# An mLSTM and FFN kernel: the first group without its empty state, the last without the state nobody reads

## The edit

In group 0 the product of `qw` and `state` is left out, with the weighting that makes `qw` and the fading of the state; the GpSimd only raises the counters that others wait for. In group 7 the weighting of keys, the state product, the fading and the addition to the state are left out. Groups 1 to 6 are as they were.

```diff
+        def first(g):
+            return isinstance(g, int) and g == 0
+        def final(g):
+            return isinstance(g, int) and g == NG - 1
...
                     dst = AT[:, k // 2, VW * (k % 2):VW * (k % 2 + 1)]
-                    nc.tensor.matmul(dst, CT[:, r, :], vext[:, b, k, :], start=True, stop=False)
-                    last = nc.tensor.matmul(dst, qw[:, r, :], state[:, r, :], start=False, stop=True)
+                    last = nc.tensor.matmul(dst, CT[:, r, :], vext[:, b, k, :], start=True, stop=first(g))
+                    if not first(g):
+                        last = nc.tensor.matmul(dst, qw[:, r, :], state[:, r, :], start=False, stop=True)
                 last.then_inc(num_done, 1)
...
             def state_step(g, b):
-                if absent(g):
+                if absent(g) or final(g):
                     passed["at"] += 1
                     return
...
             def state_update(g, b):
-                if absent(g):
+                if absent(g) or final(g):
                     return
...
                 pool.wait_ge(bc_in[b], bc_in_at)
+                if first(g):
+                    pool.sem_inc(qw_ready, 1)
+                    return
                 pool.wait_ge(tp_out, tp_out_at)
...
             def weigh_keys(g, b):
-                if absent(g):
+                if absent(g) or final(g):
                     return
...
             def fade_state(g, b):
-                if absent(g):
+                if absent(g) or final(g):
+                    return
+                if first(g):
+                    pool.sem_inc(st_faded, 1)
                     return
                 num_done_at, = values(pool, g * 4 + (b + 1))
                 pool.wait_ge(num_done, num_done_at)
```

## The program it belongs to

```python
log_D = fg_mat + ig[..., None, :]              # fg_mat: differences of the summed log forget gates, lower triangle
max_log_D = jnp.max(log_D, axis=-1, keepdims=True)
D = jnp.exp(log_D - max_log_D)
qk = jnp.einsum('bnsd,bntd->bnst', qh, kh) / jnp.sqrt(jnp.float32(DH))
C = qk * D
normalizer = jnp.maximum(jnp.abs(C.sum(-1, keepdims=True)), jnp.exp(-max_log_D))
h = jnp.einsum('bnst,bntd->bnsd', C / (normalizer + EPS_BACKEND), vh)
...
x = x + _L0_xattn_ref(_layernorm(x, axis=-1), ctx_1024, ctx_1024, ...)
x = x + _L0_ffn_ref(_layernorm(x, axis=-1), L0_ffn_w_gate, L0_ffn_w_up, L0_ffn_w_down)
# ffn: bitlinear(silu(bitlinear(x, w_gate)) * bitlinear(x, w_up), w_down), weights to -1, 0, 1, activations to 8 bits
```

## Where the time went without the edit

| | |
|---|---|
| median of 3 runs | 669.63 us (666.18 to 672.85) |
| profiled execution, its time | 671.53 us |
| its span | 669.4 us |
| mean granted TensorE clock | 0.967 |
| busy share TensorE, VectorE, ScalarE, GpSimd | 87%, 82%, 71%, 47% |

### One profiled run, no edit

One profiled execution on the slowest core, in us unless ns is written; L12 is line 12 of the kernel. 1 busy time (PEld: TensorE's weight loads), 2 busy tenths in 40 slices (PEclk: granted clock), 3 DMA queues, 4 the chain that ended last, 5 costly groups with the idle time before them and its releaser, 6 DMA issues. The chain is left out here.

```text
span 669.4 us, 12808 instructions
## 1 busy us (share of the span) xinstructions
PE 579.8 (87%) x3630; PEld 376.8 (56%) x3630; DVE 550.0 (82%) x1446; ACT 476.1 (71%) x716; POOL 315.1 (47%) x491
## 2 busy tenths in 40 slices
PE   0834575889999999999999999999999998999996
PEld 0824464556655666476556656665556664556442
DVE  3149777888989998998899898989898899889863
ACT  1878676467967886688858786879678876755753
POOL 1013637635464645554663566454646456354200
PEclk9999766889999999999999999999999999899999
DMA  8944632201126202530242123411160041000001
GB/s 329 363 134 151 251 110 108 83 0 49 28 78 209 68 0 81 174 94 30 79 171 80 47 79 97 154 47 36 71 222 33 0 158 61 20 1 17 32 16 48
DMA packets 34209, 63.76 MB, mean 95 GB/s; under 512 B 2688, under 2 KB 19200, under 8 KB 31616
## 3 DMA queue, kind: packets, MB, share of 16 engines
q1 hardware_dynamic: 33600, 62.92, 27.3%
q10 hardware_dynamic: 576, 0.44, 0.4%
HBM read 54.84 MB, written 8.52 MB: 95 GB/s over the span
## 5 line engine op out<-in xcount | busy, mean ns | idle before, releaser
L564 PE MATMUL GU<-WQ,xqT 128*128 128x512 bf16 x1024 | 242.3, 384 | 6.3 <-DVE FF L1175 6.3
L564 PEld LDWEIGHTS GU<-WQ,xqT 128*128 128x128 bf16 x1024 | 97.9, 99 | 110.3 <-issue 10.2
L594 PE MATMUL ACC<-WQ,FF 128*128 128x512 bf16 x512 | 115.8, 379 | 2.2 <-ACT FF L820 2.2
L801 ACT ACTIVATE FF<-GU,cgu 128x512 f32<-128x512 f32 x128 | 86.4, 687 | 22.0 <-PE GU L564 19.6
L1175 DVE TENSOR_TENSOR FF<-FF,GU 128x512 f32<-128x512 f32 x128 | 85.1, 680 | 14.6 <-ACT FF L801 11.6
L594 PEld LDWEIGHTS ACC<-WQ,FF 128*128 128x128 bf16 x512 | 49.5, 98 | 58.2 <-ACT FF L820 2.6
L809 ACT ACTIVATE FF<-FF,magic,hs 128x1024 f32<-128x1024 f32 x64 | 79.0, 1239 | 3.1 <-DVE hs L1206 3.1
L767 ACT ACTIVATE work<-AT,pb 128x128 f32<-128x128 f32 x128 | 47.9, 452 | 16.7 <-POOL pb L1468 16.3
L512 PE MATMUL AT<-vext,CT 128*128 128x129 f32 x256 | 54.1, 295 | 4.8 <-ACT gate_parts L705 3.8
L1454 POOL TENSOR_SCALAR pb<-den 128x4 f32<-128x4 f32 x32 | 7.0, 218 | 101.9 <-DVE den L1113 101.9
L513 PE MATMUL AT<-state,qw 128*128 128x129 f32 x256 | 52.4, 289 | 0.0
(11 more groups left out here) (117 smaller groups left out, 1237.3 us busy)
## 6 DMA issues: line engine op xcount, KB each, us to landing
bc<-gate_rows SPq DMA_DIRECT2D x32, 512.0 KB, 6.2
xin<-in_x SPq DMA_DIRECT2D x32, 256.0 KB, 2.8
kT<-in_ctx_t SPq DMA_DIRECT2D x8, 1024.0 KB, 5.0
vext<-in_ctx SPq DMA_DIRECT2D x32, 256.0 KB, 3.5
out<-FF SPq DMA_DIRECT2D x32, 256.0 KB, 2.5
WQ<-in_w_gate SPq DMA_DIRECT2D x4, 1024.0 KB, 12.9
FF<-in_w_up SPq DMA_DIRECT2D x4, 1024.0 KB, 14.6
FF<-in_w_down SPq DMA_DIRECT2D x4, 1024.0 KB, 4.6
```

The costliest lines, as they stand in the source:

```text
L564: last = nc.tensor.matmul(dst, xqT[:, b, P * k:P * (k + 1)], w[:, k, 512 * j:512 * (j + 1)], start=(k == 0), stop=(k == KC - 1))
L594: last = nc.tensor.matmul(ACC[:, :], hT[:, b % 2, P * k:P * (k + 1)], WD[:, k, :], start=(k == 0), stop=(k == JT - 1))
L801: nc.scalar.activation(sg[:, j % 2, :], GU[:, 2 * (j % 2), :], ACT.Silu, scale=cgu[:, b, 0:1]).then_inc(silu_done, 1)
```

## Forecast, written ahead of the run

TensorE was taken to bound the last group, and the chain holding the AT banks to count in the first, with TensorE at half clock. 3.2 us plus about 2.4 us made 5.6 us off 669.63: 664 us, range 658.5 to 669.

## Measured

The changed kernel took 658.77 us (median of 4 runs, 657.15 to 662.51) beside 670.72 us for the kernel before (a fourth run has joined its three). The two medians are 11.95 us apart. Here it gives 10.6 us, about twice the forecast 5.6 us.

A forecast was written before the change was run, and what follows sets the result against it.

The forecast's parts named there:

- the last group's term: Last group: leaving out the state products on TensorE was to give 3.2 us in sum.
- the first group's too small: First group: leaving out the product with the empty state was to give about 2.4 us in sum.
- within 1%: Whole kernel: the outcome that the time changes by no more than 1%, given a chance of 0.58.
- should give 2.8 us: Last group's dense part: three of four state products, 0.92 us each, no idle time before them, to give 2.8 us.
- The fourth product: Last group: the earlier state product, followed by a short wait for VectorE, was given 0.4 us.
- the first two batches give nothing: First group, first two batches: gain mostly swallowed as ScalarE is at weight scaling; counted as nothing.
- the weighting and fading ran beside other work: First group, GpSimd: fading and weighting ran beside other work, so leaving them out gives nothing.
- one row, that of the second batch: First group: ScalarE at weight scaling until 96.67 reads the sums only at 96.68, right when the product ended.
- the third batch's product pass on 1.7 us: First group, third batch: gate product starts behind the numerators, so leaving out the product should pass on 1.7 us.
- The fourth batch's 0.9 us: First group, fourth batch: adds 0.9 us before transposes wait for quantized rows; other waits may take a part.
- the strongest way to the other side: TensorE's clock before about 110 us: full clock some 7 us later, costing about 4 us; time about 671 us.
- swallowed: First group, first two batches: the product's gain mostly lost behind ScalarE's weight scaling, so given nothing.

The follow-up runs named there:

- a kernel that does the same work there as the one before: Only the last group's state product, weighting of keys, fading and addition left out of the kernel before, first group unchanged; 666.73 us, ratio 0.9952.

## Review

### Why the prediction was right in its direction and range, and wrong in its sizes

**What caused the gain.** Mainly the first group's part (no product with the empty state, no weighting of queries and no fading): alone it made the kernel 4.8 us faster (665.29 us, ratio 0.9929), and its halves give more together than each by itself. With the product with the empty state left out alone the kernel took 668.47 us (ratio 0.9985, 1.0 us), with the weighting and fading on GpSimd left out alone 669.01 us (0.9995, 0.3 us), and neither is told apart from no change. In the traces, up to the first group's fourth numerators, leaving out the product alone brought 1.4 us, the weighting and fading alone 1.5 and all of it 3.9, counted from the first transpose and against a kernel that does the same work there as the one before; so up to 1 us is the pair effect. Another 1.0 to 1.2 us came ahead of the first transpose, for a reason that stays open. The last group's part (no state product and nothing that goes with it) alone gave 666.73 us (ratio 0.9952), and both parts in a repeat 662.94 us (0.9887), 7.6 us; the first measurement of the same kernel had shown 10.6 us.

**Time and range.** The forecast was 664 us in a range of 658.5 to 669; measured were 658.77 us, just inside, and 662.94 us in the repeat. The direction was right. That the time fell inside the range is in part luck: the last group's term was too large and the first group's too small. The chance of over 1% faster had been put at 0.37, with "within 1%" the likelier; both measurements were over 1%.

**Last group: right bound, term too large by the trace.** The forecast took TensorE as what bounds the kernel there, with no idle time before its state products, and counted 3.2 us of the 3.7 that were removed. From the last group's first numerators to the end the kernel took 94.25 us before, 92.95 with this part alone and 92.68 with both: 1.3 to 1.6 us, although TensorE's busy time there fell by 3.36 us. At one place TensorE now waits 2.25 us for VectorE's multiplication where it had waited 1.21, at two others 0.46 and 0.63 us for ScalarE where it had not waited. The step that failed is "should give 2.8 us" for the three state products without idle time before them: the stretch that holds them, from the last group's second numerators to the end, became 0.9 us shorter (79.87 before, 79.02 and 78.96 after). The fourth product, put at 0.4 us, gave 0.4 to 0.7. No idle time before an instruction says that TensorE was late, and not by how much; the next engine stood right behind. The measured time of that part alone, 3.2 us, agrees with the forecast but its interval of 1.3 to 5.1 us holds 1.5 as well, so the time cannot decide between the two and the smaller size rests on the traces.

**First group, first batch: the step that failed.** The forecast let the first two batches give nothing and said that the weighting and fading ran beside other work. For the second batch that was right: ScalarE reads the sums only when its weight scaling ends, with or without the product, and the next numerators came at most 0.2 us closer. For the first batch ScalarE had stood idle for 1.98 us before the sums. VectorE was the other half: two of its weight roundings took 1.3 to 1.7 and 1.6 us beside the weighting on GpSimd, and 1.23 and 0.69 us without it; a later one took 1.41 us with it and 0.69 without. So two delays ended side by side ahead of the first batch's statistics. With the product alone left out VectorE was still at its rounding; with the weighting alone left out it waited 0.87 us for the sums. Counted from the first transpose, the statistics came 0.4 us sooner than in the kernel before without the product, 1.3 us without the weighting and fading, and 2.2 us without any of them. Against a second kernel that does the same work there these are 0.0, 0.9 and 1.9 us, so the product alone may have given nothing. The forecast took one row, that of the second batch, for both, and priced GpSimd by its own path and not by what it does to VectorE. The Trainium skill, "GPSIMD Engine Reference", section 1 "Specifications", says that GpSimd shares its SBUF interfaces with VectorE and contends with instructions of VectorE in a two-port mode or with two SBUF inputs; the stretched roundings agree with that, though no run shows in which mode they ran.

**First group, third and fourth batch: right path, the product's terms too large and the fading missed.** The forecast had the third batch's product pass on 1.7 us through the chain that holds the PSUM banks `AT`, which serve numerators and state products in turn. From the start of its numerators to the gate product it took 3.55 us before (110.57 - 107.02) and 1.85 after (105.30 - 103.45), so the 1.7 us were free at that point. From the third to the fourth numerators it took 10.89 us with the first part alone; before it was 14.13, and 12.88 in the kernel with only the last group's part, which does the same work there. The two differ by 8 gate matmuls at half clock (3.23 us against 1.89), so 12.88 is the better measure and the gain is 2.0 us. It splits: with the product alone left out it took 11.55 us, so 1.3 us are the product's; with the weighting and fading alone left out 12.22, so 0.7 us are theirs. The fourth batch's 0.9 us are not seen: from its numerators to the second group's it took 28.59 us without the product and 28.47 with it, both with 8 gate matmuls at half clock in part (3.10 and 2.92 us). The fading, priced at nothing, had a price: with it kept and the rest of the first part left out the kernel took 667.80 us, and its trace lost 0.7 us before the fourth numerators and 0.8 us behind them.

**The clock as the strongest way to the other side.** The forecast feared that fewer matmuls in the first group would bring full clock later and cost 4 us. It did not: the gate product after the third numerators began at half clock (5.29 us for 16 matmuls, 3.62 at full clock), but the price of 1.7 us fell into the wait for ScalarE behind it (2.30 us before, 0.78 after), and full clock came no later: the kernel before has it from 110.57, the one after within that gate product, which ends at 110.6. The clock mattered in another way. Two executions of the changed kernel differ by 5.8 us in span, and stretches with matmuls at half clock after short waits make up 4.9 us of it: 8 gate matmuls took 3.45 us in the one and 1.89 in the other, the last down product 5.31 and 3.63. That also explains a good part of the 13.5 us between the traced pair before and after: the execution of before has such stretches at 118, at 139 and from 567 to 575 us, where its matmuls took some 5 us more than at full clock; that of after has none there.

### What to carry to other kernels

When two engines reach a shared step within a microsecond of each other, taking work off one can give little and off both more than the sum (here 0.0 and 0.9 us, and 1.9 together): look at both ends at that step before a term is called swallowed, and test the parts one by one and together. Price GpSimd's work also by what VectorE's instructions beside it take longer. Idle time of zero before a product doesn't say how far the next engine is behind, so in a dense tail do not count on all of what is removed: here 1.3 to 1.6 us came of 3.7. Two executions of one kernel differed by 4.9 us, 0.7%, through TensorE's clock alone, so small changes want several runs and landmarks in more than one trace.

### What had not been expected of the hardware

In places of little work the clock falls in one execution and not in another. In 4 us windows of a second execution of the changed kernel (columns are the stretch, its length, busy us of PE, PEld, DVE, ACT and POOL, then clock, DMA share and GB/s) the clock was at half level for part of 132 to 136, when TensorE had been busy 1.53 of the 4 us before:

```profile
128.00:132.00 4.00, 1.53 (x10) 0.96 (x11) 3.70 (x12) 2.46 (x4) 0.65 (x1) 0.94 0.00 0
132.00:136.00 4.00, 4.00 (x19) 2.38 (x18) 3.80 (x12) 2.67 (x5) 0.74 (x2) 0.64 0.02 4
```

The first execution of the same kernel was even less busy in the same window and stayed at full clock:

```profile
128.00:132.00 4.00, 1.39 (x11) 1.00 (x12) 3.70 (x11) 2.33 (x4) 0.78 (x1) 1.00 0.00 0
132.00:136.00 4.00, 4.00 (x35) 3.21 (x32) 3.93 (x12) 3.53 (x6) 0.74 (x2) 1.00 0.02 4
```

The Trainium skill, "TensorE: Matmul & The Clock Gate", Part 1, says that the window in which activity is judged runs freely and that the outcome therefore varies from run to run; the two traces agree with that.

The granted clock of a stretch and the durations in it need not agree. Between 80 and 100 us it stands at 1.00 in the first execution of the changed kernel and at 0.50 in the second, yet 8 numerator matmuls take 2.06 us in both, twice the 1.05 us that they take at full clock (114.35). There the durations are the better witness.

The constants at the very start landed earlier in some kernels: VectorE's first use of them came after 5.0 to 5.3 us of waiting in all four traces in which both the product and the weighting are gone, and after 6.2 to 6.4 us in the four others. That is 1.1 us of the gain in the first group, and part of what the two halves seem to give only together. Each kernel but the changed one was traced once; why a load at the start should depend on the change, and whether it does, is open and wasn't tried.
